# Gathered expert tiles unrolled with constant waits, one index column a tile, and landing waits only at a change of expert

### What is the reference?

```python
# first layer: an int8-quantized gated MLP on 4 batches of 512 tokens, added to x
# second layer: 2048 tokens, 8 experts, each token goes to its 2 best experts
    top_vals, top_idx = jax.lax.top_k(xt @ w_router, 2)
    probs = jax.nn.softmax(top_vals, axis=1)
    w = jnp.zeros((N, E)).at[jnp.arange(N)[:, None], top_idx].add(probs)
    g = jnp.einsum('nc,ecf->enf', xt, w1)          # C = 512, F = 256
    u = jnp.einsum('nc,ecf->enf', xt, w3)
    h = jax.nn.silu(g) * u
    outs = jnp.einsum('enf,efc->enc', h, w2)
    y = jnp.einsum('enc,ne->nc', outs, w)
    return x + tanh(g_ffn) * y
```

### Which lines change?

The 39 tiles are written out on all engines, so that every wait is on a constant and every tile has its own column `idx`, which serves both its gather and its scatter. The markers between wait and operation go. `scattered` becomes two semaphores, one for each `yo` buffer, and ScalarE waits for them itself. A scatter waits for the one right before it only where the expert changes; otherwise the landing that it waits for on the other semaphore is one behind. That count comes from a table, built in four more small VectorE steps before the tiles begin. TensorE reads the expert number of a tile two tiles ahead and once instead of twice. Two gathers of columns beyond the last tile are no longer issued, or awaited, in the form that the loop had.

```diff
+    f[:, C_LAND:C_LAND + TCOLS] = (np.arange(TCOLS)[None, :] - 1) // 2
         def tiles(eng, body):
-            body(0, 0)
-            with eng.Fori(0, (TILES - 3) // AHEAD) as turn:
-                for k in range(1, AHEAD + 1):
-                    body(turn * AHEAD + k, k % AHEAD)
-            body(TILES - 2, (TILES - 2) % AHEAD)
-            body(TILES - 1, (TILES - 1) % AHEAD)
+            for g in range(TILES):
+                body(g, g % AHEAD)
...
+            step(nc.vector.scalar_tensor_tensor(since, tiles1, 1.0, fst, ALU.subtract, ALU.subtract))
+            step(nc.vector.scalar_tensor_tensor(since, cnt, float(E), since, ALU.is_lt, ALU.mult))
+            step(nc.vector.scalar_tensor_tensor(land, since, 0.0, consts[:, C_LAND:C_LAND + TCOLS], ALU.is_equal, ALU.add))
+            step(nc.vector.tensor_scalar(t_land, land, 16.0, None, ALU.mult))
...
                 act.wait_ge(y_ps, g + 1)
-                if not isinstance(g, int) or g >= 1:
-                    act.wait_ge(yo_free, g)
+                if g >= 2:
+                    act.wait_ge(scattered[s], 16 * (g // 2))
                 act.wait_ge(wcol_done, g + 1)
...
-            def gather(g, q_):
-                nc.gpsimd.tensor_copy(idx_g[:, q_:q_ + 1], list_column(g)).then_inc(idx_g_done, 1)
-                pool.wait_ge(idx_g_done, g + 1)
-                passed(1)
-                pool.indirect_dma_start(xg[q_], None, rows, bass.IndirectOffsetOnAxis(idx_g[:, q_:q_ + 1], 0)
-                                        ).then_inc(gathered[q_], 16)
+            def gather(g):
+                col = pool.value_load(nth(t_list[0:1, :], g), min_val=0, max_val=E * LT - 1)
+                nc.gpsimd.tensor_copy(nth(idx, g), slots[:, bass.ds(col, 1)]).then_inc(idx_done, 1)
+                if g >= AHEAD:
+                    pool.wait_ge(xT_ps, g - AHEAD + 1)
+                    pool.wait_ge(wcol_done, g - AHEAD + 1)
+                pool.wait_ge(idx_done, g + 1)
+                pool.indirect_dma_start(xg[g % AHEAD], None, rows, bass.IndirectOffsetOnAxis(nth(idx, g), 0)
+                                        ).then_inc(gathered[g % AHEAD], 16)
+            def scatter(g):
+                s = g % 2
+                if 1 <= g <= 2:
+                    pool.wait_ge(scattered[1 - s], 16)
+                if g >= 3:
+                    landed = pool.value_load(nth(t_land[0:1, :], g), min_val=16, max_val=8 * (TILES + 1))
+                    pool.wait_ge(scattered[1 - s], landed)
+                    one = consts[:, C_E:C_E + 1]
+                    nc.gpsimd.tensor_tensor(nth(landed_cell, g), one, one, ALU.mult)
+                pool.wait_ge(y_sb, g + 1 + 2)
+                pool.indirect_dma_start(out_rows, bass.IndirectOffsetOnAxis(nth(idx, g), 0), yo[s], None,
+                                        compute_op=ALU.add).then_inc(scattered[s], 16)
             def tile(g, q_):
-                s = q_ % 2
                 if exists(g + AHEAD):
-                    pool.wait_ge(xT_ps, g + 1)
-                    pool.wait_ge(wcol_done, g + 1)
-                    passed(0)
-                    gather(g + AHEAD, q_)
-                nc.gpsimd.tensor_copy(idx_s[:, s:s + 1], list_column(g)).then_inc(idx_s_done, 1)
-                pool.wait_ge(idx_s_done, g + 1)
-                pool.wait_ge(y_sb, g + 1 + 2)
-                if isinstance(g, int) and g == 0:
-                    passed(2)
-                else:
-                    pool.wait_ge(scattered, g * 16)
-                    passed(2).then_inc(yo_free, 1)
-                pool.indirect_dma_start(out_rows, bass.IndirectOffsetOnAxis(idx_s[:, s:s + 1], 0), yo[s], None,
-                                        compute_op=ALU.add).then_inc(scattered, 16)
+                    gather(g + AHEAD)
+                scatter(g)
...
-            def gate_up(g, s, between=None):
-                e = expert_of(g)
+            def gate_up(g, s, e, between=None):
...
-            def down(g, s):
-                e = expert_of(g)
+            def down(g, s, e):
...
+            expert = {g: expert_of(g) for g in range(2)}
+
             def tile(g, q):
                 s = q % 2
+                def between():
+                    if exists(g + 2):
+                        expert[g + 2] = expert_of(g + 2)
+                    turn_h(g, s)
```

More of the change, by code:

```diff
@@ L43 @@
 C_MAG = C_G1 + TCOLS
-C_NMAG, C_HALF, C_NHALF, C_E, C_IE, C_END = (C_MAG + n for n in (1, 2, 6, 10, 14, 14 + E))
+C_NMAG, C_HALF, C_NHALF, C_E, C_IE, C_LAND, C_END = (C_MAG + n for n in (1, 2, 6, 10, 14, 14 + E, 14 + E + TCOLS))
 H_ID, H_TRI, H_ONE, H_PRE, H_SUM, H_IOTA, H_TOK, H_IT, H_END = 0, 128, 256, 384, 416, 424, 552, 680, 696
@@ L179, in build @@
         slots = carve([E * LT], u32)
-        idx_g, idx_s = carve([AHEAD], u32), carve([2], u32)
+        idx, landed_cell = carve([TCOLS], u32), carve([TCOLS])
         wcols = carve([TCOLS])
@@ L184, in build @@
         ended, ended_te = carve([TCOLS, E]), carve([TCOLS, E])
-        cnt, fst, tmp_t = carve([TCOLS]), carve([TCOLS]), carve([TCOLS])
+        cnt, fst, tmp_t, since = carve([TCOLS]), carve([TCOLS]), carve([TCOLS]), carve([TCOLS])
+        land, t_land = carve([TCOLS]), carve([TCOLS], i32)
         ident = consts[:, C_ID:C_ID + P]
@@ L239, in build @@
         r_tables, r_slots = sem("r_tables"), sem("r_slots")
-        yo_free = sem("yo_free")
-        idx_g_done, idx_s_done = sem("idx_g_done"), sem("idx_s_done")
+        idx_done = sem("idx_done")
         gathered = [sem(f"gathered{q_}") for q_ in range(AHEAD)]
@@ L245, in build @@
         hhi_ready, hlo_ready, hT_ps, hT_sb = sem("hhi_ready"), sem("hlo_ready"), sem("hT_ps"), sem("hT_sb")
-        y_ps, y_sb, scattered = sem("y_ps"), sem("y_sb"), sem("scattered")
+        y_ps, y_sb, scattered = sem("y_ps"), sem("y_sb"), [sem(f"scattered{s}") for s in range(2)]
         def full(eng, b, use):
@@ L292, in tiles @@
         def tiles(eng, body):
-            body(0, 0)
-            with eng.Fori(0, (TILES - 3) // AHEAD) as turn:
-                for k in range(1, AHEAD + 1):
-                    body(turn * AHEAD + k, k % AHEAD)
-            body(TILES - 2, (TILES - 2) % AHEAD)
-            body(TILES - 1, (TILES - 1) % AHEAD)
+            for g in range(TILES):
+                body(g, g % AHEAD)
         def exists(g):
-            return not isinstance(g, int) or g < TILES
+            return g < TILES
         def nth(v, g):
@@ L696, in _ @@
             nc.vector.memset(cells[:, 24:25], 0.0).then_inc(y_sb, 2)
-            nc.vector.memset(cells[:, 25:26], 0.0).then_inc(yo_free, 1)
             nc.vector.memset(cells[:, 26:27], 0.0).then_inc(rows_st, 1)
@@ L1034, in _ @@
             pool.wait_ge(x1_st, 16 * B)
-            def list_column(g):
+            def gather(g):
                 col = pool.value_load(nth(t_list[0:1, :], g), min_val=0, max_val=E * LT - 1)
-                return slots[:, bass.ds(col, 1)]
-            def gather(g, q_):
-                nc.gpsimd.tensor_copy(idx_g[:, q_:q_ + 1], list_column(g)).then_inc(idx_g_done, 1)
-                pool.wait_ge(idx_g_done, g + 1)
-                passed(1)
-                pool.indirect_dma_start(xg[q_], None, rows, bass.IndirectOffsetOnAxis(idx_g[:, q_:q_ + 1], 0)
-                                        ).then_inc(gathered[q_], 16)
+                nc.gpsimd.tensor_copy(nth(idx, g), slots[:, bass.ds(col, 1)]).then_inc(idx_done, 1)
[5 more added lines that the diff above has]
+                                        ).then_inc(gathered[g % AHEAD], 16)
@@ L1064, in tile @@
-                pool.indirect_dma_start(out_rows, bass.IndirectOffsetOnAxis(idx_s[:, s:s + 1], 0), yo[s], None,
-                                        compute_op=ALU.add).then_inc(scattered, 16)
+                    gather(g + AHEAD)
+                scatter(g)
             for g in range(AHEAD):
-                gather(g, g)
+                gather(g)
             tiles(pool, tile)
             for q_ in range(AHEAD):
-                pool.wait_ge(gathered[q_], 16 * ((TCOLS - 1 - q_) // AHEAD + 1))
@@ L1072, in _ @@
-            pool.wait_ge(scattered, 16 * TILES)
+                pool.wait_ge(gathered[q_], 16 * ((TILES - 1 - q_) // AHEAD + 1))
+            for s in range(2):
+                pool.wait_ge(scattered[s], 16 * ((TILES + 1 - s) // 2))
         @block.tensor
@@ L1204, in turn_x @@
                 ps = bank[q % 2][:, :].bitcast(f16)
-                pe.wait_ge(gathered[q], (g - q) * (16 // AHEAD) + 16)
+                pe.wait_ge(gathered[q], 16 * (g // AHEAD) + 16)
                 for j in range(2 * CD):
@@ L1253, in down @@
                 low_products(*operands).then_inc(y_ps, 1)
+            expert = {g: expert_of(g) for g in range(2)}
             def tile(g, q):
                 s = q % 2
+                def between():
+                    if exists(g + 2):
+                        expert[g + 2] = expert_of(g + 2)
+                    turn_h(g, s)
                 if exists(g + 1):
```

(6 more changed lines are left out.)

### Where does the old version spend its time?

How to read it: one execution, slowest core, us unless ns; L and a number is a source line. 1 busy time by engine, 2 the same in 40 slices (tenths; PEclk the granted TensorE clock), 3 DMA queues, 4 the chain that set the end, 5 groups by cost and what they waited for, 6 DMA issues and landing times.

```text
span 509.2 us, 8390 instructions
## 1 busy us (share of the span) xinstructions
PE 345.3 (68%) x2178; PEld 216.8 (43%) x2179; DVE 316.7 (62%) x762; ACT 209.2 (41%) x348; POOL 311.4 (61%) x428
## 2 busy tenths in 40 slices
PE   0628667665877388324541799998999989898920
PEld 0516444654456356212441555554444445444410
DVE  2685999999999999887959244433333433334310
ACT  1657667653866297506350033332222222232210
POOL 0483357936596558674746537676676767676651
PEclk9958879676886689557555999999999999999985
DMA  7535614640274015520511325556555565656542
GB/s 239 191 97 192 218 42 164 210 167 0 74 263 161 1 41 173 202 89 37 206 49 37 94 56 92 119 86 104 102 100 109 91 117 88 107 98 102 107 68 36
DMA packets 33314, 57.67 MB, mean 113 GB/s; under 512 B 2896, under 2 KB 13392, under 8 KB 33296
## 3 DMA queue, kind: packets, MB, share of 16 engines
q0 software_dynamic: 8896, 21.31, 23.4%
q1 hardware_dynamic: 24400, 36.14, 21.0%
HBM read 38.71 MB, written 18.74 MB: 113 GB/s over the span
## 4 chain that ended last, share of the span: by engine, by line
issue 22%; POOL 15%; DVE 14%; POOLq 8%; PE 3%; DMA 3%; ACT 0%; DVEq 0%; ACTq 0%
POOL gate_cell L930 7%; POOLq L1037 7%; DVE arena L519 3%; DMA out<-arena 2%; POOL arena L1055 1%; DVE arena L641 1%; POOL arena L1044 1%; POOL out L1064 1%; DVE arena L434 1%; DVE arena L531 1%; DVE small L391 1%; DVE small L441 1%; POOL arena L1041 1%; DVE small L396 1%; DVE arena L506 1%
## 5 line engine op out<-in xcount | busy, mean ns | idle before, releaser
L1093 PE MATMUL bank<-consts,arena 128*128 128x128 f32 x384 | 76.1, 357 | 50.8 <-ACT arena L818 14.6
L930 POOL TENSOR_TENSOR gate_cell<-consts 128x1 f32<-128x1 f32 x127 | 48.0, 378 | 68.3 <-DMA out<-arena 51.1
L1093 PEld LDWEIGHTS bank<-consts,arena 128*128 128x128 f32 x384 | 60.4, 183 | 65.3 <-issue 41.2
L1064 POOL DMA_INDIRECT out<-arena x39 | 63.2, 1619 | 7.8 <-issue 3.7
L1213 PE MATMUL bank<-w,arena 128*128 x156 | 59.4, 381 | 12.4 <-issue 12.4
L1214 PE MATMUL bank<-w,arena 128*128 x156 | 59.1, 379 | 0.0
L764 DVE COPY arena<-bank 128x256 int32<-128x256 int32 x39 | 16.6, 425 | 66.7 <-PE bank L1242 65.1
L750 DVE COPY arena<-bank 128x512 int32<-128x512 int32 x39 | 27.0, 692 | 40.2 <-PE bank L1207 40.2
L916 ACT ACTIVATE arena<-bank,arena 128x512 f32<-128x512 f32 x39 | 26.7, 685 | 54.5 <-POOL gate_cell L930 54.5
L1044 POOL DMA_INDIRECT arena<-rows,arena x41 | 42.3, 1033 | 6.1 <-issue 0.4
L903 ACT ACTIVATE arena<-bank 128x256 f32<-128x256 f32 x39 | 15.0, 384 | 72.0 <-PE bank L1219 72.0
(11 more groups left out here) (139 smaller groups left out, 772.4 us busy)
## 6 DMA issues: line engine op xcount, KB each, us to landing
arena<-in_L_ffn_w SPq DMA_DIRECT2D x24, 512.0 KB, 3.6
arena<-in_x SPq DMA_DIRECT2D x8, 1024.0 KB, 6.4
rows<-arena SPq DMA_DIRECT2D x4, 1056.0 KB, 4.2
arena<-in_fside_BxS2xS SPq DMA_DIRECT2D x4, 1024.0 KB, 5.6
out<-arena SPq DMA_DIRECT2D x4, 1024.0 KB, 6.0
arena<-in_ctx SPq DMA_DIRECT2D x4, 512.0 KB, 3.5
arena<-rows,arena POOLq DMA_INDIRECT x41, 3.8
out<-arena POOLq DMA_INDIRECT x39, 4.8
```

The costliest lines, as they stand in the source:

```text
L930: return nc.gpsimd.tensor_tensor(gate_cell[:, c:c + 1], one, one, ALU.mult)
L1064: pool.indirect_dma_start(out_rows, bass.IndirectOffsetOnAxis(idx_s[:, s:s + 1], 0), yo[s], None, compute_op=ALU.add).then_inc(scattered, 16)
L1093: ins = nc.tensor.transpose(ps[:, i * P:(i + 1) * P], src[:, i, c * P:(c + 1) * P], ident)
```

### How fast was the old version?

| what | before |
|---|---|
| median time, 3 runs | 512.17 us (511.85 to 513.67) |
| span of the profiled execution | 509.2 us |
| TensorE (PE) matmuls, busy | 345.3 us, 68% |
| GpSimd busy | 311.4 us, 61% |
| scatter, L1064 | 39, mean 1619 ns; 4.8 us from issue to landing |
| gather, L1044 | 41, mean 1033 ns; 3.8 us from issue to landing |
| mean busy share of the DMA engines, 320 to 480 us | 57.1% |
| waits of the marker L930 for a scatter to land, 320 to 480 us | 38.9 us over 31 |
| waits of the `yo` write L916 for L930, 320 to 480 us | 45.9 us over 29 |

### What did the forecast say?

GpSimd's scatter chain, 5.24 us a turn, was taken as the bound, then TensorE's 4.55 us: 27.5 us earlier, less about 1 and about 3 us, leaves 23.5 us; 512.2 - 23.5 gives 489 us, range 484 to 500 us.

### Faster or slower?

Faster: a run takes 4.1% less time than it did.

The changed kernel takes 491.45 us (489.17 to 493.12, four runs) beside 512.92 us for the kernel before on the same chip: a ratio of 0.9587, 95% interval 0.9558 to 0.9616. It is faster by 21.5 us, inside the predicted range of 484 to 500 us and 2.5 us above the point forecast. The profiled execution spans 489.5 us, where the one of before spans 509.2 us.

A forecast was written before the change was run, and what follows sets the result against it.

The forecast's parts named there:

- A scatter is issued, it lands, the marker runs, the next scatter goes: GpSimd chain said to bound the stretch from about 290 us to the end; one turn 5.24 us, 1.27 us of it idle.
- GpSimd's own work in a turn is 3.97 us, I leave it near 4.0 us: GpSimd's turn without the landing: 5.24 - 1.27 = 3.97 us; index copy and markers go, a count load comes, near 4.0 us.
- It is then below TensorE's 4.55 us, which becomes the limit: In the tiles, GpSimd's turn near 4.0 us falls below TensorE's 4.55 us a tile, which then sets the pace.
- the slack on GpSimd: GpSimd's spare time in the tiles, near 4.0 us against TensorE's 4.55 us, making up changes of expert over the next tiles.
- About 3 us for the changes of expert: Loss of about 3 us in the tiles, as each change of expert still waits for a landing.
- the sum: Last scatter at 299.68 + 38 x 4.55 = 472.6 us, 27.5 us earlier, before deducting about 1 us and about 3 us.
- About 1 us for four more VectorE steps: Loss of about 1 us ahead of the tiles, for four added VectorE steps.
- The fear that written-out streams cost time: Five engines' tile code fetched anew; stalling one engine 1 us a tile gives 5.55 us turns, about 523 us; slower: chance 0.05.

### Why was the prediction right, and which steps of it were not?

**The outcome needs two things at once.** The mean turn of the scatters fell from 5.27 to 4.66 us, 23.4 us over 38 turns; a start 1.0 us later and an end 2.6 us longer leave the 19.7 us by which the profiled execution is shorter. The landing is out of the turn, and GpSimd's own work in a turn is smaller. A turn of the scatters is as long as the longest of three: a scatter issued, landed and followed by the next one, 5.24 us in the kernel before; GpSimd's own instructions for a tile; and TensorE's tile, 4.55 us. The change shortens the first two. With only the landing taken out of the turn, in the loop as it was, the kernel took 507.64 us against 507.76 us, a ratio of 0.9995: GpSimd's own work then filled 5.04 to 5.13 us. With everything but the relaxed landing the ratio was 1.0111, with turns of 5.28 us. With both it is 0.9587, with turns of 4.27 us inside an expert. Which part of the rest shortens GpSimd's own work (one index copy instead of two, one marker a tile instead of three, constants instead of registers) no run separates. Relaxing the landing is thus worth 1.0111 / 0.9587 = 1.055, over 5%, in the changed kernel (two chips compared by their ratios), and nothing in the kernel before.

**"A scatter is issued, it lands, the marker runs, the next scatter goes" as the chain that bounds the tiles: right.** Putting that one wait back into the changed kernel, by one comparison in a table, brought the whole gain back to nothing. The wait can't be dropped where the expert changes: the Trainium skill, "DMA: Bandwidth & Descriptors", section "Two DMAs through the same engine are not ordered", names the completion semaphore as the ordering that a kernel has. No run here left that wait out.

**"GpSimd's own work in a turn is 3.97 us, I leave it near 4.0 us": too low, and the step that failed.** In the changed kernel it is 4.27 us. 3.97 us was the old turn less the idle time that the trace showed, and that turn had no load of a landing count and two more markers. Taking the two markers away bought nothing there: from the start of one scatter to the start of the gather behind it the old turn took 401.54 - 399.15 = 2.39 us with two markers in it, the new one 377.67 - 375.08 = 2.59 us with none, 0.79 us of it idle between the index copy and the gather:

```profile
401.54 1.03 POOL L1044 DMA_INDIRECT arena<-rows,arena  x1
...
377.67 1.02 POOL L1044 DMA_INDIRECT arena<-rows,arena  x1 [0.79 <-DVE arena L754]
```

From the gather to the next scatter it is 1.66 us beside 404.39 - 401.54 - 1.27 = 1.58 us. How much the load costs depends on where it stands. In the changed kernel it comes right behind the gather, and the marker after it starts 1.05 us after the gather, as soon as the gather's 1.02 us are over; the scatter then starts 0.61 us after that marker. In the loop with the relaxed landing it came behind an index copy, and the marker started 0.73 us after that copy's end. What the change took off this chain is the second index copy and two of three markers; no run shows why the gather starts late.

**"It is then below TensorE's 4.55 us, which becomes the limit": right, but with next to no room.** In the changed kernel TensorE is busy for 159.41 of the 160 us from 300 to 460 us, and in the changed kernel with five more rounds of dummy transposes ahead of the tiles the scatters follow it at (460.36 - 300.94) / 35 = 4.55 us a tile, with GpSimd waiting for ScalarE. But GpSimd's chain, with seven changes of expert among its turns, needs the same: with less work for TensorE its mean turn was (453.86 - 299.23) / 34 = 4.55 us. A changed kernel without four of TensorE's 18 large matmuls a tile, 0.75 us less at 3.80 us in the first tiles, came out at a ratio of 0.9576 (0.9541 to 0.9611), the same as 0.9587. So 4.55 us a tile was a good figure, and that the slack on GpSimd, with the changes of expert counted in, comes to nothing was not foreseen.

**"About 3 us for the changes of expert": about the right size by luck, for the loss came from other places.** Landings waited for at a change of expert never reached TensorE: in the trace no write of `yo` waited for one. Behind a change of expert the scatters started up to 2.5 us after ScalarE had ended the write that they send; inside the experts that fell again, to 0.4 us at 379.33 us. The last filled tile alone does not show it: GpSimd waited 1.94 us for ScalarE there, but had no gather to issue any more. The last scatter went at 477.74 us against 299.68 + 1 + 38 x 4.55 = 473.6 us by the sum, 4.1 us later. Of this, 5.25 + 5.11 + 5.04 - 3 x 4.55 = 1.7 us stand at the end, where three empty tiles each wait for the scatter before. The other 161.64 - 35 x 4.55 = 2.4 us are TensorE's: 12 of its tiles took 4.60 to 4.88 us. In them the load of an expert number, which the change put ahead of the transposes of the hidden part (L1224), took up to 0.95 us instead of 0.31 us, and these transposes started late:

```profile
L1224 PEldq TENSOR_LOAD <-arena x35: 297/308/947, 300.1 to 457.3; - x35
```

Why the load is sometimes long is open.

**"About 1 us for four more VectorE steps": the steps cost 0.9 us,** and did not show: the first gather went at 283.79 us, where it had gone at 283.94 us. In the profiled execution the first tile cost more: the granted clock, which had been 1.00, 2.4 GHz, in the kernel before, was 0.50, 1.2 GHz, from 288 to 292 us, behind an idle time of TensorE of 2.24 us, and the first scatter came 1.02 us later. Not foreseen either were 2.6 us more from the last scatter to the end of the span (11.8 us against 9.1 us).

**The fear that written-out streams cost time was worth stating, for another reason than the one given.** Written out and otherwise unchanged, the kernel took 526.95 us, a ratio of 1.0422 to the kernel before on its chip. Most of it was not fetching: GpSimd's scatter started 0.70 us after the marker that stands behind the landing wait, and not 0.34 us, 38 x 0.36 = 13.7 us in all. With one more marker, which took the waits for the index copy and for ScalarE's result ahead of it, the distance was 0.34 us again and the kernel took 510.81 us, a ratio of 1.0072. The changed kernel is not free of this: in the turns that a landing ends its scatter starts 0.34 us behind the marker, in the turns inside an expert mostly 0.6 us.

### What carries over to other kernels?

A wait that ends an engine's idle time is worth at most the distance to the next chain, and that chain can hide work in the idle time: before taking a landing out of a turn, add up everything the engine must do in one turn, with what the new wait itself needs. Taking either limit away alone may show nothing, so a failed half is no proof against the whole. When loops are written out, look at which waits end up right in front of a DMA: in these runs it started sooner when the operation ahead of it had long been held by the last wait alone. A load of a count showed less behind a long DMA issue than behind a small copy.

### What did the runs show of the hardware that was not expected?

Written-out code is fetched in 17 packets, 0.28 MB in all, on one queue, where the looped kernel has 8. Some long landings fall together with them. The changed kernel's DMA view of the stretch from 379 to 386 us, which holds its 6.44 us turn:

```profile
DMA packets 346, 0.87 MB, mean 125 GB/s; under 512 B 62, under 2 KB 62, under 8 KB 345
...
q8 instruction: 1, 0.02, 1.8%
```

The one packet over 8 KB is the instruction packet. 1.8% of 16 engines over 7 us is 2.0 us on a single engine, which also carries its share of the scatter. With every landing awaited, five turns of 5.86 to 6.37 us were near such a packet, with only the tiles written out three of 6.47 to 6.90 us. Other such packets passed without a long turn. In the changed kernel with five more rounds of dummy transposes such a packet fell into the same two changes of expert that took 6.44 and 6.55 us in the changed kernel, and there they took 4.87 and 5.26 us. The first of them, 378.4 to 383.2 us:

```profile
q8 instruction: 1, 0.02, 1.1%
```

No run changed this alone, so it is a coincidence in time and not shown as a cause. The Trainium skill, "Runtime: NRT & Kernel Launch", section "Instruction fetch mechanics", says that code is refilled in 16 KiB blocks, that this is mostly hidden, and that kernels prefer full unrolling where they can. The size agrees with 0.28 MB / 17 = 16.5 KB. Whether "hidden" holds for a chain that waits for landings no run settles. Full unrolling was no gain here by itself: 4.2% slower, and 0.7% slower with the waits parted.

All profiled kernels with written-out tiles took 11.4 to 11.8 us from the last scatter to the end of the span, and the two with a loop 9.1 and 8.8 us. The difference is one instruction of GpSimd at the very end, 6.44 us in each of the six and 3.70 or 3.71 us in the two; here the changed kernel and the kernel before:

```profile
L96 POOLq DRAIN  x1: 6442/6442/6442, 482.8 to 482.8; - x1
...
L95 POOLq DRAIN  x1: 3704/3704/3704, 505.3 to 505.3; - x1
```

Why it takes longer stays open.

The granted clock of the first tile was not tied to the change: with nearly the same instructions up to the first tiles, on two chips, the kernel with only the tiles written out kept 1.00 from 286 to 294 us and the one with the added marker had 0.50 from 290 to 294 us; the first scatters went at 298.63 and 302.00 us. Five more rounds of dummy transposes didn't keep it up. The same kernel before took 512.92, 506.07 and 507.76 us on three chips.
